# S x ahead of the values on TensorE, the score bias read from PSUM, value copies behind the exponentials, and the epsilon of the norms added on GpSimd

## The chip, the cores and the metric

The kernel runs on one core of a Trainium2 chip. The metric is the device time of one execution in microseconds (us). Five engines work at the same time: TensorE (PE; its weight loads are listed as PEld), VectorE (DVE), ScalarE (ACT), GpSimd (POOL) and SyncE (SP), which issues DMAs. Each has its own queue of instructions and takes them in order; between engines only semaphores set an order.

## The reference

There are 64 graphs of 128 nodes with 256 features, `x` [64, 128, 256] and `adj` [64, 128, 128] (about 6% nonzero, and the diagonal). Each graph passes two blocks, and each block ends in a residual and a norm over features without gain:

```python
H = (adj != 0)
w = adj[:, 0, :]                              # first row
Dn, Be = 1 / (H @ w), 1 / H.sum(axis=1)       # 0 where the sum is 0
def conv(x, W, b):
    return Dn * (H @ (Be * (H.T @ (x @ W.T)))) + b
h = layer_norm(relu(conv(x, W1, b1)), gamma, beta)   # 512 wide
x = layernorm(x + conv(h, W2, b2) + x)
q, k, v = x @ Wq.T + bq, x @ Wk.T + bk, x @ Wv.T + bv
p = adj * exp(q @ k.T)
x = layernorm(x + (p / p.sum(axis=2)) @ v)
```

## The kernel before

**Tiling.** Two graphs make a pair, and there are 32 pairs. Every tile has 128 partitions (the nodes, or 128 features) and both graphs side by side. The node matrix S = H Be H^T is built once for a pair (`node_matrix`) and used in both convolutions, so that a convolution is S x (`sx`), then times W1 (`out1`); or S h (`sh`), then times W2 (`out2`). The two convolutions' dense products, the score product's weights and the values are computed in three passes (`three_passes`): each operand is split into a high part, copied by ScalarE, and a low part, the difference, made by VectorE (`split_sx`, `split_sh`, `split_x1T`: tiles `sx_hi`, `sx_lo` and so on). The small products (S, S x, S h, the scores, the attention) run in plain float32.

**Rounds.** Every engine runs the same software pipeline, written out by hand: `iteration(p)` is one round, in which pair p gets its S and its S x, pair p-1 its first convolution, pair p-2 the norm of h and the second convolution, pair p-3 its norm (x1), z, values and scores, pair p-4 its attention, pair p-5 its last norm and its output. The order in the rounds' code is the order of the queue. Rounds 8 to 27 run in a loop of four rounds (`over_pairs`), the others are unrolled, and the last ones (the drain) have less and less to do.

**TensorE's round** (L436 to L450): `sh` for both graphs, x1 transposed, attention, `out2` of graph 1, `out1` of graphs 1 and 0, `out2` of graph 0, S, z, values, S x, scores. All accumulators stand in eight PSUM banks: S and S x share one, `out1` and the attention share two (`b_att = b_out1`), the second convolution has two, x1T, z and the scores share `b_attn`, and the values have two (`b_val`). So a product waits for its inputs and also for the readers of what stood in its bank: `out1` waits for `y_pre_ready` (L360), since `y_pre` is computed from the attention's banks.

**The score bias.** The values' weights carry one more column (column D of `wvT`), so that x1 times it gives the key side of the bias of the scores. `copy_values` (ScalarE, L567) copies D+1 columns of each bank of values into `val`; column D+1 of `val` is a constant 1, which makes the attention product give the row sums too. `score_bias` (VectorE, L801) adds a constant to column D of `val` and writes `r_bias`, which `exponential` (ScalarE, L575) uses as its bias. GpSimd's `weigh` multiplies the exponentials `e_mat` by `adjT` and gives `pT`, which the attention waits for.

**The norms.** For each of the three norms VectorE computes statistics (`bn_stats`) and moments (`bn_aggr` into `ln_mv`), adds epsilon (`ln_ve`), and GpSimd raises `ln_ve` to the power -0.5 (`rsqrt`, L922, `ln_rstd`). For h VectorE then makes `ln1_shift` and ScalarE `h_norm`; for x1 VectorE subtracts and scales (`normalise_x1`, L783, tile `x1`, in the rows `x`); for y GpSimd makes `ln_neg` and `ln_shift`, and ScalarE writes `y` (`normalise_y`). Names that differ in a number only stand as one in the rows: `ln_mv` is `ln1_mv`, `ln2_mv` or `ln3_mv`.

Of the kernel before, what the change touches and what calls it, by code (L numbers as in the profile page):

```python
# [33 lines left out]
P = 128  # L34
G = 2
# [35 lines left out]
def build(nc, x, adj, w1, b1, gamma, beta, w2, b2, wq_w, wq_b, wk_w, wk_b, wv_w, wv_b, out):  # L71
# [27 lines left out]
    with ExitStack() as ctx:  # L99
# [33 lines left out]
        zero_row = sb("zero_row", [P, G])  # L133

# [163 lines left out]
        def _(pe):  # L298
# [137 lines left out]
            def iteration(p):  # L436
                sh(p.back(2), 1)
                sh(p.back(2), 0)
                x1_transposed(p.back(3))
                attention(p.back(4))  # L440
                out2(p.back(2), 1)
                out1(p.back(1), 1)
                out1(p.back(1), 0)
                out2(p.back(2), 0)
                node_matrix(p)
                z_transposed(p.back(3))
                values(p.back(3))
                sx(p, 0)
                sx(p, 1)
                scores(p.back(3))  # L450
# [3 lines left out]
            pe.wait_ge(consts_set, 4)  # L454
# [20 lines left out]
        def _(act):  # L475
# [91 lines left out]
            def copy_values(p):  # L567
                if p.exists():
                    wait(act, att_done, p.back(1).number + 1)
                    wait(act, val_done, p.number + 1)  # L570
                    for g in range(G):
                        last = act.activation(val[:, g, 0:D + 1], b_val[g][:, 0:D + 1], ACT.Copy)  # L572
                    last.then_inc(val_copied, 1)
# [22 lines left out]
            def iteration(p):  # L596
# [3 lines left out]
                split_sx(p.back(1))  # L600
# [9 lines left out]
                copy_values(p.back(3))  # L610
# [18 lines left out]
            copy_s(pair(2))  # L629
            over_pairs(act, iteration, start=3, end=PAIRS + 2)  # L630

            exponential(pair(PAIRS - 2))
            split_x1T(pair(PAIRS - 1))
# [3 lines left out]
            copy_values(pair(PAIRS - 1))  # L637
# [4 lines left out]
        def _(dve):  # L642
# [33 lines left out]
            def split_wvT():  # L676
# [6 lines left out]
                dve.wait_ge(consts_set, 4)  # L683
# [32 lines left out]
            ln1 = (h_relu, relu_done, ln1_stats, stats1, ln1_mv, mv1, ln1_ve, ve1, EPS, rstd1)  # L716
            ln2 = (u, u_ready, ln2_stats, stats2, ln2_mv, mv2, ln2_ve, ve2, EPS / 4, rstd2)
            ln3 = (y_pre, y_pre_ready, ln3_stats, stats3, ln3_mv, mv3, ln3_ve, ve3, EPS, shift3)
# [7 lines left out]
            def moments_can_start(p, ln):  # L726

                stats_done, taken = ln[3], ln[9]
# [5 lines left out]
            def moments(p, ln):  # L734

                stats, mv, mv_done, ve, ve_done, eps = ln[2], ln[4], ln[5], ln[6], ln[7], ln[8]
                if p.exists():
                    for g in range(G):
                        last = dve.bn_aggr(mv[:, g, :], stats[:, g, :])
                    last.then_inc(mv_done, 1)  # L740
                    wait(dve, mv_done, p.number + 1)
                    dve.tensor_scalar(ve[:, :], mv[:, :, 1], eps, None, ALU.add).then_inc(ve_done, 1)  # L742
# [58 lines left out]
            def score_bias(p):  # L801
                if p.exists():
                    wait(dve, exp_done, p.back(1).number + 1)
                    wait(dve, val_copied, p.number + 1)
                    dve.tensor_scalar(r_bias[:, :], val[:, :, D], bqbk, None, ALU.add).then_inc(r_ready, 1)
# [13 lines left out]
            def iteration(p):  # L819
# [12 lines left out]
                moments_can_start(p.back(5), ln3)  # L832
                score_bias(p.back(4))
                moments(p.back(5), ln3)
                node_weights(p.back(1))
                normalise_x1(p.back(3))
                split_sx(p.back(1))
# [56 lines left out]
        def _(pool):  # L894
# [6 lines left out]
            pool.memset(val[:, :, D + 1:D + 2], 1.0).then_inc(consts_set, 1)  # L901
# [20 lines left out]
            def rsqrt(p, ve, ve_done, rstd, rstd_done):  # L922

                wait(pool, ve_done, p.number + 1)
# [29 lines left out]
            def rstd_of_h(p):  # L954
                if p.exists():
                    for g in range(G):
                        wait(pool, h_ready[g], p.back(1).number + 1)
                    rsqrt(p, ln1_ve, ve1, ln1_rstd, rstd1)

            def rstd_of_x1(p):  # L960
                if p.exists():
                    wait(pool, x1_ready, p.back(1).number + 1)
                    rsqrt(p, ln2_ve, ve2, ln2_rstd, rstd2)

            def rstd_of_y(p):
                if p.exists():
                    wait(pool, y_ready, p.back(1).number + 1)
                    rsqrt(p, ln3_ve, ve3, ln3_rstd, rstd3)
# [33 lines left out]
            pool.wait_ge(consts_set, 4)  # L1002
# [51 lines left out]
```

## Time and profile before

| what | value |
|---|---|
| median of 3 runs | 494.2 us (494.12 to 494.89) |
| profiled execution, its own time | 494.53 us |
| its span, first to last instruction | 492.7 us |
| mean granted TensorE clock | 0.983 of full speed |
| TensorE busy, matmuls and weight loads | 464.0 us (94%), 431.9 us (88%) |
| VectorE busy | 382.4 us (78%) |
| GpSimd busy | 287.7 us (58%) |
| ScalarE busy | 277.9 us (56%) |
| DMA | 27.90 MB, mean 57 GB/s |

Matmuls are pipelined, and the profile models their ends, so that one lasts about twice as long in a row as the next one's start is away; a busy TensorE is not one at its peak. In a row of the timeline several instructions of one form that follow each other are merged (x2, x8), the first number is the start in us from the span's start and the second the time to the last one's end. What stands in brackets is the idle time of the engine before the row and what ended it.

### The profile page before, as it was taken

To read this page: it belongs to the slowest core of one execution; us is meant where nothing else is said; L and a number is where in the kernel's file an instruction comes from. 1 tells how busy PE (TensorE), PEld (TensorE's weight loads), DVE (VectorE), ACT (ScalarE), POOL (GpSimd) and SP (SyncE) were. 2 spreads that over 40 slices of the span, in tenths; PEclk is the share of its full clock that TensorE was granted. 3 is DMA by queue.
4 is the path that set the end of the run, shared out by engine and by line. 5 is a ranking of instruction groups with operands and counts; after the bars stand their busy time and mean duration, and the time that the engine had idled before them with its cause. 6 is when DMAs were issued, how large, how long until landed. Compare 5 with 4: busy or idle time off the path is not lost.

```text
span 492.7 us, 11659 instructions
## 1 busy us (share of the span) xinstructions
PE 464.0 (94%) x3364; PEld 431.9 (88%) x3364; DVE 382.4 (78%) x1294; ACT 277.9 (56%) x584; POOL 287.7 (58%) x428
## 2 busy tenths in 40 slices
PE   3787999999999999999999999999999999999981
PEld 2687999999999999999999999999999999999870
DVE  2667788888888788887888888888888888887742
ACT  2334466555565665556656655566566555665642
POOL 2235556656675566566765666667566556676532
PEclk9988999999999999999999999999999999999995
DMA  8211010112212102111211021212111111110001
GB/s 260 102 45 43 3 50 23 59 65 65 67 65 65 32 34 64 64 64 64 64 64 34 31 64 64 64 64 64 59 33 36 64 65 54 55 35 33 21 23 43
DMA packets 19966, 27.90 MB, mean 57 GB/s; under 512 B 2528, under 2 KB 10976, under 8 KB 19936
## 3 DMA queue, kind: packets, MB, share of 16 engines
q1 hardware_dynamic: 19296, 26.75, 16.7%
q10 hardware_dynamic: 576, 0.79, 0.5%
q8 instruction: 14, 0.23, 0.2%
q14 instruction: 16, 0.13, 0.1%
q0 software_dynamic: 64, 0.00, 0.0%
HBM read 19.14 MB, written 8.39 MB: 56 GB/s over the span
## 4 chain that ended last, share of the span: by engine, by line
PE 86%; DVE 2%; issue 2%; ACT 1%; POOL 0%; ACTq 0%; DVEq 0%; POOLq 0%
PE bank L300 19%; PE bank L301 18%; PE bank L302 18%; PE bank L371 11%; PE bank L433 6%; PE bank L423 5%; PE bank L350 5%; PE bank L390 3%; PE bank L341 3%; DVE x L789 0%; POOL ln_rstd L925 0%; DVE y_pre L816 0%; DVE sh_lo L772 0%; ACT h_norm L533 0%; ACT val L572 0%
## 5 line engine op out<-in xcount | busy, mean ns | idle before, releaser
L925 POOL TENSOR_TENSOR ln_rstd<-ln_ve,neg_half 128x2 f32<-128x2 f32 x96 | 69.8, 727 | 132.1 <-DVE ln_ve L742 132.1
L526 ACT ACTIVATE h_relu<-h_pre 128x512 f32<-128x512 f32 x64 | 40.4, 632 | 115.5 <-DVE h_pre L757 115.1
L300 PE MATMUL bank<-w2g_hi,sh_hi 128*128 128x256 f32 x256 | 74.6, 291 | 1.1 <-DVE sh_lo L772 1.1
L302 PE MATMUL bank<-w2g_hi,sh_lo 128*128 128x256 f32 x256 | 72.1, 282 | 0.0
L301 PE MATMUL bank<-w2g_lo,sh_hi 128*128 128x256 f32 x256 | 72.1, 282 | 0.0
L371 PE MATMUL bank<-s_mat,h_norm 128*128 128x128 f32 x512 | 66.1, 284 | 5.1 <-ACT h_norm L533 5.1
L371 PEld LDWEIGHTS bank<-s_mat,h_norm 128*128 128x128 f32 x512 | 62.6, 200 | 6.2 <-issue 5.0
L300 PEld LDWEIGHTS bank<-w2g_hi,sh_hi 128*128 128x128 f32 x256 | 48.1, 188 | 9.5 <-issue 7.8
L757 DVE SCALAR_TENSOR_TENSOR h_pre<-bank,dn,b_rows 128x512 f32<-128x512 f32 x64 | 47.7, 747 | 6.8 <-PE bank L302 4.1
L300 PE MATMUL bank<-w1T_hi,sx_hi 128*128 128x512 f32 x128 | 52.1, 407 | 0.2 <-DVE y_pre L816 0.2
L302 PE MATMUL bank<-w1T_hi,sx_lo 128*128 128x512 f32 x128 | 50.4, 394 | 0.0
L301 PE MATMUL bank<-w1T_lo,sx_hi 128*128 128x512 f32 x128 | 50.2, 392 | 0.0
L533 ACT ACTIVATE h_norm<-h_relu,ln_shift,ln_rstd 128x512 f32<-128x512 f32 x64 | 48.5, 809 | 3.0 <-DVE ln_shift L765 2.9
L301 PEld LDWEIGHTS bank<-w2g_lo,sh_hi 128*128 128x128 f32 x256 | 48.2, 188 | 1.5
L302 PEld LDWEIGHTS bank<-w2g_hi,sh_lo 128*128 128x128 f32 x256 | 48.2, 188 | 0.0
L563 ACT ACTIVATE zT<-bank,small 128x256 f32<-128x256 f32 x64 | 26.8, 470 | 35.2 <-PE bank L302 35.2
L772 DVE TENSOR_TENSOR sh_lo<-bank,sh_hi 128x512 fp32r<-128x512 f32 x64 | 43.8, 684 | 2.6 <-ACT sh_hi L540 2.6
L952 POOL TENSOR_TENSOR resid<-x_in,beta_term 128x512 f32<-128x512 f32 x32 | 41.2, 1289 | 5.3 <-POOL beta_term L943 4.7
L724 DVE BATCH_NORM_STATS2 ln_stats<-h_relu 128x6 f32<-128x512 f32 x64 | 43.7, 683 | 0.5 <-ACT h_relu L526 0.5
L979 POOL TENSOR_TENSOR x_bv<-x,bv_rows 128x512 f32<-128x512 f32 x32 | 41.4, 1295 | 3.1 <-DVE y_pre L816 3.1
L540 ACT ACTIVATE sh_hi<-bank 128x512 fp32r<-128x512 f32 x64 | 39.1, 611 | 4.1 <-PE bank L371 3.9
L919 POOL TENSOR_TENSOR hb<-hT,be 128x256 f32<-128x256 f32 x32 | 19.6, 614 | 36.8 <-DVE be L700 36.8
(97 smaller groups left out, 1277.3 us busy)
## 6 DMA issues: line engine op xcount, KB each, us to landing
x_in<-in_x_dram SPq DMA_DIRECT2D x32, 256.0 KB, 2.7
out_dram<-y SPq DMA_DIRECT2D x32, 256.0 KB, 2.1
adj_in<-in_adj_dram SPq DMA_DIRECT2D x32, 128.0 KB, 2.7
adjT<-in_adj_dram SPq DMA_DIRECT2D x32, 128.0 KB, 2.5
w1T<-in_L_gnn_W_dram SPq DMA_DIRECT2D x1, 512.0 KB, 5.6
w2T<-in_L_gnn_W_dram ACTq DMA_DIRECT2D x1, 512.0 KB, 6.0
wvT<-in_L_gnn_Wv_w_dram ACTq DMA_DIRECT2D x1, 256.0 KB, 6.7
wq_nat<-in_L_gnn_Wq_w_dram SPq DMA_DIRECT2D x1, 256.0 KB, 6.6
```

The costliest lines, as they stand in the source:

```text
L300: pe.matmul(psum, hi, r_hi, start=start, stop=False)
L301: pe.matmul(psum, hi, r_lo, start=False, stop=False)
L302: return pe.matmul(psum, lo, r_hi, start=False, stop=stop)
L371: last = pe.matmul(b_conv2[g][:, hc * C:(hc + 1) * C], h_norm[:, g, hc * P:(hc + 1) * P], s_mat[:, p.slot, g, 0:C], start=True, stop=True)
L526: act.activation(h_relu[:, g, :], h_pre[:, g, :], ACT.Relu).then_inc(relu_done[g], 1)
L533: act.activation(h_norm[:, g, :], h_relu[:, g, :], ACT.Identity, scale=ln1_rstd[:, g:g + 1], bias=ln1_shift[:, g:g + 1]).then_inc(h_ready[ ...
L724: dve.bn_stats(stats[:, g, :], src[:, g, :]).then_inc(stats_done[g], 1)
L757: dve.scalar_tensor_tensor(h_pre[:, g, :], b_out1[g][:, :], dn[:, p.slot, g:g + 1], b1_rows[:, :], ALU.mult, ALU.add).then_inc(pre1_done[g ...
L772: dve.tensor_tensor(sh_lo[:, g], b_conv2[g][:, :].rearrange("p (c n) -> p c n", c=HC), sh_hi[:, g].bitcast(F32), ALU.subtract).then_inc(sh ...
L925: pool.tensor_tensor(rstd[:, :], ve[:, :], neg_half[:, :], ALU.pow).then_inc(rstd_done, 1)
L952: pool.tensor_tensor(resid[:, p.slot], x_in[:, p.slot], beta_term[:, :, :], ALU.add).then_inc(resid_ready, 1)
L979: pool.tensor_tensor(x1_bv[:, :, :], x1[:, :, :], bv_rows[:, :].unsqueeze(1).to_broadcast([P, G, D]), ALU.add).then_inc(x1_bv_ready, 1)
```

## The change

The diff has four parts.

- TensorE: in `iteration`, `values` goes from before the two `sx` to behind them.
- ScalarE: `copy_values` moves from the round's end (for pair p-3) to behind `exponential` (for pair p-4), copies D columns and no longer column D, and waits for `r_ready`; `split_sx` takes the place at the round's end, for pair p and no longer for p-1 in the next round.
- VectorE: `score_bias` waits for the values' matmuls (`val_done`) and reads column D from the two banks, one instruction for each graph; `split_sx` goes ahead of the moments of y, and these ahead of `score_bias`; the addition of epsilon is gone.
- GpSimd: `rsqrt` first adds epsilon, from two new constant tiles, and then waits for its own addition. The two constant columns of `val` are set once.

```diff
@@ TensorE, iteration @@
                 z_transposed(p.back(3))
-                values(p.back(3))
                 sx(p, 0)
                 sx(p, 1)
+                values(p.back(3))
                 scores(p.back(3))
@@ ScalarE @@
             def copy_values(p):
                 if p.exists():
                     wait(act, att_done, p.back(1).number + 1)
+                    wait(act, r_ready, p.number + 1)
                     wait(act, val_done, p.number + 1)
                     for g in range(G):
-                        last = act.activation(val[:, g, 0:D + 1], b_val[g][:, 0:D + 1], ACT.Copy)
+                        last = act.activation(val[:, g, 0:D], b_val[g][:, 0:D], ACT.Copy)
                     last.then_inc(val_copied, 1)
...
                 exponential(p.back(4))
-                split_sx(p.back(1))
+                copy_values(p.back(4))
                 split_sh(p.back(2), 1)
...
                 copy_s(p)
                 copy_zT(p.back(3))
-                copy_values(p.back(3))
+                split_sx(p)
...
             copy_s(pair(2))
+            split_sx(pair(2))
             over_pairs(act, iteration, start=3, end=PAIRS + 2)

             exponential(pair(PAIRS - 2))
+            copy_values(pair(PAIRS - 2))
             split_x1T(pair(PAIRS - 1))
...
             copy_zT(pair(PAIRS - 1))
-            copy_values(pair(PAIRS - 1))
@@ VectorE @@
                     for g in range(G):
                         last = dve.bn_aggr(mv[:, g, :], stats[:, g, :])
                     last.then_inc(mv_done, 1)
-                    wait(dve, mv_done, p.number + 1)
-                    dve.tensor_scalar(ve[:, :], mv[:, :, 1], eps, None, ALU.add).then_inc(ve_done, 1)
...
             def score_bias(p):
                 if p.exists():
                     wait(dve, exp_done, p.back(1).number + 1)
-                    wait(dve, val_copied, p.number + 1)
-                    dve.tensor_scalar(r_bias[:, :], val[:, :, D], bqbk, None, ALU.add).then_inc(r_ready, 1)
+                    wait(dve, val_done, p.number + 1)
+                    for g in range(G):
+                        last = dve.tensor_scalar(r_bias[:, g:g + 1], b_val[g][:, D:D + 1], bqbk, None, ALU.add)
+                    last.then_inc(r_ready, 1)
...
                 moments(p.back(3), ln2)
                 moments_can_start(p.back(5), ln3)
+                split_sx(p.back(1))
+                moments(p.back(5), ln3)
                 score_bias(p.back(4))
-                moments(p.back(5), ln3)
                 node_weights(p.back(1))
                 normalise_x1(p.back(3))
-                split_sx(p.back(1))
                 split_sh(p.back(2), 1)
@@ GpSimd @@
-            pool.memset(val[:, :, D + 1:D + 2], 1.0).then_inc(consts_set, 1)
+            pool.memset(eps_row[:, :], EPS).then_inc(consts_set, 1)
+            pool.memset(eps_quarter[:, :], EPS / 4).then_inc(consts_set, 1)
+            pool.memset(val[:, :, D:D + 2], 1.0).then_inc(consts_set, 1)
...
-            def rsqrt(p, ve, ve_done, rstd, rstd_done):
-
+            def rsqrt(p, mv, mv_done, eps, ve, ve_done, rstd, rstd_done):
+
+                wait(pool, mv_done, p.number + 1)
+                pool.tensor_tensor(ve[:, :], mv[:, :, 1], eps, ALU.add).then_inc(ve_done, 1)
                 wait(pool, ve_done, p.number + 1)
                 pool.tensor_tensor(rstd[:, :], ve[:, :], neg_half[:, :], ALU.pow).then_inc(rstd_done, 1)
```

The order on ScalarE around the end of a round in the unrolled part, before (`zT` ends the work for z, `h_norm` begins the next round):

```order
L511 ACTIVATE s_mat<-bank 128x260
L563 ACTIVATE zT<-bank,small 128x256 x2
L572 ACTIVATE val<-bank 128x257 x2
L533 ACTIVATE h_norm<-h_relu,ln_shift,ln_rstd 128x512 x2
L581 ACTIVATE e_mat<-bank,r_bias 128x128 x2
L519 ACTIVATE sx_hi<-bank 128x512
L540 ACTIVATE sh_hi<-bank 128x512
L592 ACTIVATE y<-y_pre,ln_shift,ln_rstd 128x256 x2
L540 ACTIVATE sh_hi<-bank 128x512
L548 ACTIVATE x1T_hi<-bank 128x512
```

And now:

```order
L513 ACTIVATE s_mat<-bank 128x260
L565 ACTIVATE zT<-bank,small 128x256 x2
L521 ACTIVATE sx_hi<-bank 128x512
L535 ACTIVATE h_norm<-h_relu,ln_shift,ln_rstd 128x512 x2
L584 ACTIVATE e_mat<-bank,r_bias 128x128 x2
L575 ACTIVATE val<-bank 128x256 x2
L542 ACTIVATE sh_hi<-bank 128x512
L595 ACTIVATE y<-y_pre,ln_shift,ln_rstd 128x256 x2
L542 ACTIVATE sh_hi<-bank 128x512
L550 ACTIVATE x1T_hi<-bank 128x512
```

`sx_hi` and `val` have changed places: `sx_hi` stands at the round's end, the value copies behind the exponentials `e_mat`.

VectorE in the middle of a round, from the shift of h to the low part of S h, before:

```order
L765 SCALAR_TENSOR_TENSOR ln_shift<-ln_mv,ln_rstd 128x2
L739 BN_AGGR ln_mv<-ln_stats 128x2 x2
L742 TENSOR_SCALAR ln_ve<-ln_mv 128x2
L805 TENSOR_SCALAR r_bias<-val,small 128x2
L739 BN_AGGR ln_mv<-ln_stats 128x2 x2
L742 TENSOR_SCALAR ln_ve<-ln_mv 128x2
L707 TENSOR_SCALAR dn_safe<-s_mat 128x2
L710 RECIPROCAL dn_rec<-dn_safe 128x2
L712 SCALAR_TENSOR_TENSOR dn<-s_mat,dn_rec 128x2
L789 TENSOR_SCALAR x<-u,ln_mv,ln_rstd 128x256 x2
L749 TENSOR_TENSOR sx_lo<-bank,sx_hi 128x512
L772 TENSOR_TENSOR sh_lo<-bank,sh_hi 128x512
```

And now:

```order
L767 SCALAR_TENSOR_TENSOR ln_shift<-ln_mv,ln_rstd 128x2
L743 BN_AGGR ln_mv<-ln_stats 128x2 x2
L751 TENSOR_TENSOR sx_lo<-bank,sx_hi 128x512
L743 BN_AGGR ln_mv<-ln_stats 128x2 x2
L808 TENSOR_SCALAR r_bias<-bank,small 128x1 x2
L711 TENSOR_SCALAR dn_safe<-s_mat 128x2
L714 RECIPROCAL dn_rec<-dn_safe 128x2
L716 SCALAR_TENSOR_TENSOR dn<-s_mat,dn_rec 128x2
L791 TENSOR_SCALAR x<-u,ln_mv,ln_rstd 128x256 x2
L774 TENSOR_TENSOR sh_lo<-bank,sh_hi 128x512
```

`sx_lo` has gone from behind `x` to ahead of the moments of y, which come ahead of `r_bias`, and the three rows `ln_ve` are gone (two of them stand in this piece).

VectorE in the last rounds of the drain, from the last but one pair's `y_pre` to the last pair's reciprocals, before:

```order
L816 SCALAR_TENSOR_TENSOR y_pre<-bank,den_rec,x_bv 128x256 x2
L724 BN_STATS ln_stats<-y_pre 128x6 x2
L805 TENSOR_SCALAR r_bias<-val,small 128x2
L739 BN_AGGR ln_mv<-ln_stats 128x2 x2
L742 TENSOR_SCALAR ln_ve<-ln_mv 128x2
L811 RECIPROCAL den_rec<-bank 128x1 x2
```

And now:

```order
L820 SCALAR_TENSOR_TENSOR y_pre<-bank,den_rec,x_bv 128x256 x2
L728 BN_STATS ln_stats<-y_pre 128x6 x2
L743 BN_AGGR ln_mv<-ln_stats 128x2 x2
L808 TENSOR_SCALAR r_bias<-bank,small 128x1 x2
L815 RECIPROCAL den_rec<-bank 128x1 x2
```

The moments of y stand ahead of `r_bias`.

## Rows read from the trace of the kernel before

**Rows 1.** Chain of work that ended last, in order of time: start, us, what

```profile
110.32 1.95 PE bank L371 x16
...
251.65 1.79 PE bank L371 x16
...
265.63 1.79 PE bank L371 x16
...
336.05 2.01 PE bank L371 x16
```

**Rows 2.** Timeline of one round, TensorE's matmuls and weight loads

```profile
253.71 1.04 PE L433 MATMUL bank<-val,pT 128*128 128x258 f32 x4
...
254.56 0.19 PEld L300 LDWEIGHTS bank<-w2g_hi,sh_hi 128*128 128x128 f32 x1 [0.22 <-issue]
...
256.12 0.47 PE L300 MATMUL bank<-w1T_hi,sx_hi 128*128 128x512 f32 x1
```

**Rows 3.** The same timeline, VectorE

```profile
250.76 0.23 DVE L805 TENSOR_SCALAR r_bias<-val,small 128x2 f32<-128x2 f32 x1 [0.58 <-ACT val L572]
...
251.82 0.73 DVE L789 TENSOR_SCALAR x<-u,ln_mv,ln_rstd 128x256 f32<-128x256 f32 x2
...
253.15 0.69 DVE L749 TENSOR_TENSOR sx_lo<-bank,sx_hi 128x512 fp32r<-128x512 f32 x1 [0.59 <-ACT sx_hi L519]
...
253.76 0.68 DVE L772 TENSOR_TENSOR sh_lo<-bank,sh_hi 128x512 fp32r<-128x512 f32 x1
...
254.78 0.23 DVE L811 RECIPROCAL den_rec<-bank 128x1 f32<-128x1 f32 x2 [0.34 <-PE bank L433]
...
255.10 0.88 DVE L816 SCALAR_TENSOR_TENSOR y_pre<-bank,den_rec,x_bv 128x256 f32<-128x256 f32 x2
```

**Rows 4.** The same timeline, ScalarE and GpSimd

```profile
251.92 0.62 ACT L581 ACTIVATE e_mat<-bank,r_bias 128x128 f32<-128x128 f32 x2
...
252.14 0.20 POOL L969 TENSOR_TENSOR ln_neg<-zero_row,ln_mv 128x2 f32<-128x2 f32 x1
...
252.42 0.60 ACT L519 ACTIVATE sx_hi<-bank 128x512 fp32r<-128x512 f32 x1
...
252.67 0.73 POOL L987 TENSOR_TENSOR pT<-adjT,e_mat 128x256 f32<-128x256 f32 x1
...
252.89 0.62 ACT L540 ACTIVATE sh_hi<-bank 128x512 fp32r<-128x512 f32 x1
```

**Rows 5.** The same timeline, second half of the round, several engines

```profile
261.02 0.39 ACT L511 ACTIVATE s_mat<-bank 128x260 f32<-128x260 f32 x1 [0.28 <-PE bank L341]
...
262.24 0.28 PE L300 MATMUL bank<-wvT_hi,x1T_hi 128*128 128x258 f32 x1
...
262.50 0.84 ACT L563 ACTIVATE zT<-bank,small 128x256 f32<-128x256 f32 x2 [1.09 <-PE bank L302]
...
263.64 0.16 DVE L765 SCALAR_TENSOR_TENSOR ln_shift<-ln_mv,ln_rstd 128x2 f32<-128x2 f32 x1
...
263.68 1.05 PE L350 MATMUL bank<-s_mat,x_in 128*128 128x128 f32 x8
...
264.49 0.81 ACT L533 ACTIVATE h_norm<-h_relu,ln_shift,ln_rstd 128x512 f32<-128x512 f32 x1
```

**Rows 6.** Timeline, ScalarE, where the loop of four rounds branches back

```profile
278.08 0.66 ACT L572 ACTIVATE val<-bank 128x257 f32<-128x257 f32 x2 [0.62 <-PE bank L302]
...
278.79 1.52 ACT L533 ACTIVATE h_norm<-h_relu,ln_shift,ln_rstd 128x512 f32<-128x512 f32 x2
```

**Rows 7.** Timeline of the drain, VectorE, ScalarE and GpSimd

```profile
480.46 0.23 DVE L805 TENSOR_SCALAR r_bias<-val,small 128x2 f32<-128x2 f32 x1 [1.53 <-ACT val L572]
...
480.77 0.62 ACT L581 ACTIVATE e_mat<-bank,r_bias 128x128 f32<-128x128 f32 x2 [0.45 <-DVE r_bias L805]
...
482.34 0.73 POOL L987 TENSOR_TENSOR pT<-adjT,e_mat 128x256 f32<-128x256 f32 x1
```

**Rows 8.** Timeline of the filling phase, VectorE

```profile
39.14 2.91 DVE L789 TENSOR_SCALAR x<-u,ln_mv,ln_rstd 128x256 f32<-128x256 f32 x2 [0.34 <-POOL ln_rstd L925]
```

More of the change, by code:

```diff
@@ L133, in build @@
         zero_row = sb("zero_row", [P, G])
+        eps_row = sb("eps_row", [P, G])
+        eps_quarter = sb("eps_quarter", [P, G])
         x_in = sb("x_in", [P, RING, G, D])
@@ L446, in iteration @@
                 z_transposed(p.back(3))
-                values(p.back(3))
                 sx(p, 0)
                 sx(p, 1)
+                values(p.back(3))
                 scores(p.back(3))
             beta_w2()
-            pe.wait_ge(consts_set, 4)
+            pe.wait_ge(consts_set, 6)
             node_matrix(pair(0))
@@ L682, in split_wvT @@
                                   ALU.subtract).then_inc(wvT_lo_ready, 1)
-                dve.wait_ge(consts_set, 4)
+                dve.wait_ge(consts_set, 6)
                 for t in (wvT_hi, wvT_lo):
@@ L713, in node_weights @@
                                              ALU.mult).then_inc(dn_ready, 1)
-            ln1 = (h_relu, relu_done, ln1_stats, stats1, ln1_mv, mv1, ln1_ve, ve1, EPS, rstd1)
-            ln2 = (u, u_ready, ln2_stats, stats2, ln2_mv, mv2, ln2_ve, ve2, EPS / 4, rstd2)
-            ln3 = (y_pre, y_pre_ready, ln3_stats, stats3, ln3_mv, mv3, ln3_ve, ve3, EPS, shift3)
+            ln1 = (h_relu, relu_done, ln1_stats, stats1, ln1_mv, mv1, rstd1)
+            ln2 = (u, u_ready, ln2_stats, stats2, ln2_mv, mv2, rstd2)
+            ln3 = (y_pre, y_pre_ready, ln3_stats, stats3, ln3_mv, mv3, shift3)
             def statistics(p, ln, g):
@@ L726, in moments_can_start @@
             def moments_can_start(p, ln):
-                stats_done, taken = ln[3], ln[9]
+                stats_done, taken = ln[3], ln[6]
                 if p.exists():
@@ L734, in moments @@
             def moments(p, ln):
-                stats, mv, mv_done, ve, ve_done, eps = ln[2], ln[4], ln[5], ln[6], ln[7], ln[8]
+                stats, mv, mv_done = ln[2], ln[4], ln[5]
                 if p.exists():
@@ L957, in rstd_of_h @@
                         wait(pool, h_ready[g], p.back(1).number + 1)
-                    rsqrt(p, ln1_ve, ve1, ln1_rstd, rstd1)
+                    rsqrt(p, ln1_mv, mv1, eps_row[:, :], ln1_ve, ve1, ln1_rstd, rstd1)
             def rstd_of_x1(p):
@@ L962, in rstd_of_x1 @@
                     wait(pool, x1_ready, p.back(1).number + 1)
-                    rsqrt(p, ln2_ve, ve2, ln2_rstd, rstd2)
+                    rsqrt(p, ln2_mv, mv2, eps_quarter[:, :], ln2_ve, ve2, ln2_rstd, rstd2)
             def rstd_of_y(p):
@@ L967, in rstd_of_y @@
                     wait(pool, y_ready, p.back(1).number + 1)
-                    rsqrt(p, ln3_ve, ve3, ln3_rstd, rstd3)
+                    rsqrt(p, ln3_mv, mv3, eps_row[:, :], ln3_ve, ve3, ln3_rstd, rstd3)
                     pool.tensor_tensor(ln3_neg[:, :], zero_row[:, :], ln3_mv[:, :, 0], ALU.subtract).then_inc(neg3, 1)
@@ L1000, in iteration @@
                 degree_term(p.back(1))
-            pool.wait_ge(consts_set, 4)
+            pool.wait_ge(consts_set, 6)
             iteration(pair(0))
```

## The prediction

> **What bounds the kernel now.** I read the chain of work that ended last first, because the page gives TensorE 94% of the span and the other engines 78% at most. The rows of S x h in that chain [rows 1] show the rhythm: in the middle of the kernel a round (one pair of graphs) begins at 251.65 us and the next at 265.63, so a round is 13.98 us, and the chain runs through TensorE's blocks with almost nothing between them. Work that is moved on another engine can only pay where TensorE stands still, so I looked next, in the timeline of one round, for the places where it does.
>
> There are two kinds. The first is in every round. The attention product begins at 253.71, `out2` has its first weight load at 254.56 after 0.22 us idle, and `out1` begins at 256.12 [rows 2]. VectorE's rows say why [rows 3]: `sh_lo` ends at 254.44 and `out2` follows 0.12 later; the last `y_pre` ends at 255.98 and `out1`, which reuses the attention's banks, follows 0.14 later. Of the 0.22 idle at the weight loads about half is covered by the products still running, so I put the loss ahead of `out2` at 0.1. Its twelve products, nearly as wide as the twelve of the values (262.24 to 263.68, 1.44 us, [rows 5]), would let `out1` begin at 254.56 + 1.44 = 256.00; it begins 0.1 later. Together 0.2 us a round.
>
> The second kind comes once in four rounds, where the engines branch back in their loop. The row of S x h is then longer: 1.95 at 110.32, 2.01 at 336.05, five such rows in all, where the others have 1.79 [rows 1]. ScalarE's rows of one of them [rows 6] show the value copies at 278.08 to 278.74 and `h_norm` right behind, at 278.79: TensorE waits there for ScalarE, and ScalarE has been held by the value copies, which could not begin before TensorE had finished the values.
>
> **S x moved ahead of the values.** The matmuls stay the same in number and size, so TensorE's own time doesn't change. Values begin at 262.24 and S x at 263.68 [rows 5], so S x moves forward by 1.44 us, and it must now be met by its input: `s_mat` is copied by 261.41 [rows 5], 0.83 us before 262.24. That cover hides the move; if it were gone, each missing 0.1 us would cost 0.1 us in each of some 29 rounds. Its row is 1.05 long, of which the last record's modelled end runs into the next block, so S x ends at 263.1 to 263.3. ScalarE's z copies end at 263.34 [rows 5], so `sx_hi` can start at about 263.4 and end at 264.0 (0.60 us, [rows 4]). Before, ScalarE was busy with the value copies from 263.94 to 264.60. The values and the scores end together where they ended before.
>
> **What this frees on ScalarE.** `h_norm` starts at 264.49 [rows 5], tied to the value copies. Its other input, `ln1_shift`, is there at 263.80 [rows 5]. With `sx_hi` done at 264.0 it can start 0.4 us earlier, which nobody needs in an ordinary round, but which is more than the 0.22 us that TensorE waits in the five long rows. So those go: 0.16 + 4 x 0.23, 1.1 us in total. I expect the loop's branch on ScalarE to stay, inside this slack.
>
> **Value copies behind the exponentials.** They take the place that `sx_hi` had: 0.66 us for two copies [rows 6] in place of 0.60 [rows 4]. So `sh_hi` comes at best as early as before, at most about 0.1 later. On VectorE `sx_lo` (0.69, and 0.59 of waiting for ScalarE ahead of it, [rows 3]) leaves its place between `x1` and `sh_lo`. `sh_hi` ends at 253.51 [rows 4]; `sh_lo` began at 253.76 and can now begin at about 253.65. `out2` begins up to 0.1 us earlier. Here I asked what is late next: `y_pre`. Its chain starts at the end of the attention matmuls: `den_rec` at 254.78 stood idle 0.34 us for them [rows 3], so VectorE was already early there, and `y_pre` ends at 255.98 whatever `sh_lo` does. So the wait ahead of `out2` turns into a wait ahead of `out1`, and an ordinary round stays at 13.98: I cost this at 0 and keep a gain of 0.08 us (the loss of 0.1, rounded down for its handover) x 20 rounds for the range.
>
> **Score bias from PSUM.** `r_bias` waited 0.58 us for ScalarE's value copies [rows 3]. Now it reads the bank, as two instructions of one column. The two reciprocals of one PSUM column take 0.23 us together [rows 3], which is the price I use; `r_bias` took 0.23 as one instruction. But `e_mat` starts at 251.92 because `h_norm` and the scores end just before it, not because of `r_bias`, done at 250.99. In an ordinary round this is worth nothing to TensorE. It matters for VectorE, which no longer stands still.
>
> **Epsilon on GpSimd.** VectorE loses three small instructions a round, GpSimd gains three. A small addition of GpSimd is its `ln_neg`, 0.20 us [rows 4]. A handover costs 0.13 us, as from `sx_hi`'s end at 253.02 to `sx_lo` at 253.15. VectorE's own addition and handover fitted in about 0.2 us, GpSimd's needs 0.33, so each chain from moments to reciprocal root becomes about 0.13 us longer. What hides it: for the norm of y, the moments no longer stand behind `r_bias` and its wait, which gives back about as much. Its consumer is `weigh`: `pT` ends at 253.40 and attention begins at 253.71 [rows 2, 4], so with a handover of 0.13 there are 0.18 us to spare. Bounds: from 0.1 better to 0.26 worse (two additions on the queue, none given back).
>
> **Start and end.** In the drain TensorE waits for single chains. VectorE stood idle 1.53 us before `r_bias` at 480.46 with the moments of y queued behind it, and GpSimd's `pT` at 482.34 came late because the root of those moments went ahead of it, although `e_mat` was done at 481.39 [rows 7]. With the moments ahead of `score_bias` (the order of VectorE's last rounds shows it) this root is over early, `pT` can start 0.13 after `e_mat`, and the last attention gains 0.7 to 0.8 us. Against it stand the additions on GpSimd: 0.13 for the very last norm, and another 0 to 0.3 in the rounds before. I take -0.5 (bounds -0.8 and +0.2). In the filling phase `x1` was slow, 2.91 us for a pair that takes 0.73 elsewhere [rows 3, 8], and `sx_lo` and `sh_lo` stood behind it. Now `sx_lo` is ahead of it: 0.69 less waiting for `out2`, 0.26 to 0.4 more from two longer root chains. I take -0.2 (bounds -0.4 and +0.3).
>
> **Sum.** -1.1 (loop rounds) - 0.5 (drain) - 0.2 (start) + 0 (ordinary rounds) = -1.8 us. The profiled execution took 494.53 for a span of 492.7; it becomes 492.7. It lies 0.33 above the median of the runs, 494.2, so I predict 492.4.
>
> **Rival: both waits go.** If `y_pre` is not what holds `out1`, the 0.08 us ahead of `out2` are saved in some 20 rounds: 1.6 more, 490.8. Against it speaks VectorE's idle time before `den_rec`. Chance 0.08.
>
> **Rival: the freed time is taken back.** The long rows could come from ScalarE's own branch at the loop's end rather than from the copies, since the value copies end only 0.05 before `h_norm` in [rows 6]; then `h_norm` is late as before, and the additions in the drain eat the 0.7. That is also how the change would fail to do what it says: VectorE waits less, and nothing that TensorE waits for comes sooner. About 494.0. Chance 0.18.
>
> **Rival, slower: GpSimd becomes late for attention.** If the three additions and their handovers push `pT` back by 0.26, it misses TensorE by 0.26 - 0.18 = 0.08, and by up to 0.15 with the queue's own waiting; it decides from 0.18 on. Over 28 rounds that is 2.2 to 4.2 us, taken from a gain of 1.8: 494.6 to 496.6, about 495.6. For it speaks that three roots stand in a row on GpSimd ahead of `weigh`; against it that the moments of y come earlier. Chance 0.13.
>
> **Rival, slower: `x1` meets `pT`.** The pair of `x1` took 2.91 us at 39.14 [rows 8] and 0.73 at 251.82 [rows 3]. In the slow case GpSimd was in its long additions over whole tiles, in the other only in instructions of two columns; `x1` ends at 252.55 and `pT` starts at 252.67. If `x1` moves back by over 0.1 us, its second half is held for about `pT`'s 0.73 and the transposes, and `sh_lo` behind, come 0.15 us or so late: 28 x 0.15 - 1.8 = +2.4, 496.6. I expect `x1` earlier by about 0.2, as two waits ahead of it are gone. Chance 0.05. The Trainium skill names the cause of such holding: by "GPSIMD Engine Reference", section Specifications, GpSimd's SBUF interfaces are shared with VectorE and contend with instructions of VectorE in a 2-port mode, and by "VectorE: DVE Perf Modes", section "Mode 2×_2P", a float32 `tensor_scalar` within SBUF is one. By that rule, the trace agrees at 39.14, and moving three additions to GpSimd puts more of them beside `x1`.
>
> **How the numbers follow.** Forecast 0.50 (its own range 491.8 to 493.2), both waits 0.08, taken back 0.18, GpSimd late 0.13, `x1` 0.05, and 0.06 for things I don't see, on both sides. A measurement of this kernel can tell about 0.2%, 1 us, from no change. Faster: 0.50 + 0.08 + 0.02 = 0.60. Same: the 0.18 and the small end of GpSimd being late, 0.21. Slower 0.19. The range reaches from both waits gone, 490.7, to the smaller half of the late `pT`, 495.2.
>
> **What would show it.** Right: S x begins about 1.4 us after z; no S x h row of the chain is longer than 1.79 in the loop; `out1` still begins 0.14 after `y_pre`, and a round stays at 13.98; `pT` ends over 0.15 before attention; the last `pT` follows `e_mat` directly. Wrong: a TensorE wait ahead of attention or of S x, or ordinary rounds that become shorter (then `y_pre` was no bound) or longer.

## The result, and the profile after

| | kernel before | kernel after |
|---|---|---|
| median of the runs | 494.5 us (494.12 to 495.66, 4 runs) | 489.3 us (488.94 to 490.11, 4 runs) |
| profiled execution: own time, span | 494.53, 492.7 us | 489.08, 486.9 us |
| mean granted TensorE clock | 0.983 | 0.985 |

The ratio is 0.989 (95% interval 0.987 to 0.992): 5.2 us faster, where 1.8 was forecast, and 489.3 lies below the range (490.7). The direction was right and the size was not.

One round after, in the timeline (start, us, engine, line, out<-in; in brackets the idle time before the row). S x h comes first, then the rows that answer to [rows 2, 3, 4]:

```profile
262.91 1.95 PE L373 MATMUL bank<-s_mat,h_norm 128*128 128x128 f32 x16
263.16 0.73 DVE L791 TENSOR_SCALAR x<-u,ln_mv,ln_rstd 128x256 f32<-128x256 f32 x2
263.71 0.66 ACT L575 ACTIVATE val<-bank 128x256 f32<-128x256 f32 x2
264.02 0.74 POOL L995 TENSOR_TENSOR pT<-adjT,e_mat 128x256 f32<-128x256 f32 x1
...
264.96 0.69 DVE L774 TENSOR_TENSOR sh_lo<-bank,sh_hi 128x512 fp32r<-128x512 f32 x1 [1.06 <-ACT sh_hi L542]
265.13 1.04 PE L435 MATMUL bank<-val,pT 128*128 128x258 f32 x4
...
265.82 0.47 PE L302 MATMUL bank<-w2g_hi,sh_hi 128*128 128x256 f32 x1
...
266.21 0.23 DVE L815 RECIPROCAL den_rec<-bank 128x1 f32<-128x1 f32 x2 [0.56 <-PE bank L435]
266.52 0.88 DVE L820 SCALAR_TENSOR_TENSOR y_pre<-bank,den_rec,x_bv 128x256 f32<-128x256 f32 x2
...
267.54 0.47 PE L302 MATMUL bank<-w1T_hi,sx_hi 128*128 128x512 f32 x1
...
273.64 1.05 PE L352 MATMUL bank<-s_mat,x_in 128*128 128x128 f32 x8
...
275.38 1.52 ACT L535 ACTIVATE h_norm<-h_relu,ln_shift,ln_rstd 128x512 f32<-128x512 f32 x2
...
275.97 1.05 PE L425 MATMUL bank<-x1T,zT 128*128 128x128 f32 x8
```

Counted from the start of S x h: `out2` begins 2.91 after it (265.82 - 262.91), where it was 3.10. The attention begins 2.22 after it in both kernels, and `out1` 4.63 after it in both, since `y_pre` ends at 267.40 and `out1` follows at 267.54, 0.14 later, as in [rows 2, 3]. `den_rec` now stands idle 0.56 for the attention (0.34 in [rows 3]): VectorE is earlier, and `y_pre` is not. So the wait ahead of `out2` has become a wait ahead of `out1`, as forecast.

The waits of VectorE grouped by what ended them, from 54 to 450 us, show the same for all rounds: total us, times, longest. Before:

```profile
DVE sx_lo L749 <- ACT sx_hi L519: 19.1, 29, 1.1
...
DVE r_bias L805 <- ACT val L572: 16.2, 28, 0.6
DVE den_rec L811 <- PE bank L433: 9.2, 27, 0.4
```

After:

```profile
DVE sh_lo L774 <- ACT sh_hi L542: 30.6, 29, 1.3
...
DVE den_rec L815 <- PE bank L435: 16.2, 29, 0.6
DVE ln_shift L767 <- POOL ln_rstd L933: 9.1, 28, 0.3
```

The waits for the value copies and for `sx_hi` are gone, 35 us of VectorE's time. They return as waits for `sh_hi` (30.6), for the attention (7 more) and for the reciprocal root of h's norm (9.1, where it was 0.3).

**Where the 5.8 us of the span went**, with the start of S x h in TensorE's timeline as the start of each round:

| stretch | before | after | difference | forecast |
|---|---|---|---|---|
| start to the third S x h | 54.19 | 53.91 | -0.28 | -0.2 |
| 29 rounds: late S x h rows [rows 1] | 1.1 | 0 | -1.1 | -1.1 |
| 29 rounds: other irregular rounds | 1.5 | 0 | -1.5 | none |
| 29 rounds: ordinary ones, each | 13.98 | 13.91 to 13.95 | -1.35 in all | 0 |
| last S x h to the end | 31.05 | 29.48 | -1.57 | -0.5 |

The 29 rounds took 407.46 us before and 403.51 after. After, all but the last, shorter one are between 13.91 and 13.95. Before, rounds of 14.29, 14.48, 14.25, 14.27 and 14.20 us and several of 14.1 stand between those of 13.98: 2.6 in all, of which the late S x h rows make 1.1.

**The irregular rounds.** Two of the waits that the forecast had missed, in VectorE's timeline before:

```profile
126.39 0.69 DVE L749 TENSOR_TENSOR sx_lo<-bank,sx_hi 128x512 fp32r<-128x512 f32 x1 [0.97 <-ACT sx_hi L519]
...
155.92 0.23 DVE L811 RECIPROCAL den_rec<-bank 128x1 f32<-128x1 f32 x2 [0.34 <-PE bank L433]
156.59 0.87 DVE L816 SCALAR_TENSOR_TENSOR y_pre<-bank,den_rec,x_bv 128x256 f32<-128x256 f32 x2 [0.44 <-DVE den_rec L811]
```

`y_pre` normally starts 0.32 after `den_rec` [rows 3], here 0.67 after it, with nothing to wait for. `sx_lo` is 0.38 late in the same way (0.97 of idle time against 0.59). The delays come back once in each pass of the loop of four rounds (`y_pre` at 212.9, 269.19, 325.53, 381.84, `sx_lo` at 182.98, 239.28, 295.64, 351.89), then 0.11 to 0.12 each. The later delays of `sx_lo` cost nothing (the round from 181.20 is 13.99 long). The two first delays and the four later ones of `y_pre` make about 1.2 of the 1.5. Counted from 0 in VectorE's instructions of the trace, waits and branches included, `sx_lo` is number 447 and `y_pre` number 575, 128 apart, and the queue of instruction transfers moves a packet of 8192 bytes within 1 us behind each first delay (at 127.06 and 157.5). This points not at what these instructions do but at where they stand in the stream.

**The drain.** VectorE, ScalarE, GpSimd and TensorE around the last attention, the rows that answer to [rows 7]:

```profile
475.67 0.34 DVE L808 TENSOR_SCALAR r_bias<-bank,small 128x1 f32<-128x1 f32 x2 [0.35 <-PE bank L304]
...
476.56 0.63 ACT L584 ACTIVATE e_mat<-bank,r_bias 128x128 f32<-128x128 f32 x2 [1.51 <-PE bank L425]
...
477.32 0.72 POOL L995 TENSOR_TENSOR pT<-adjT,e_mat 128x256 f32<-128x256 f32 x1 [0.15 <-issue]
...
478.15 1.11 PE L435 MATMUL bank<-val,pT 128*128 128x258 f32 x4 [1.70 <-ACT val L575]
```

And of before, the row of the same attention:

```profile
483.16 2.06 PE L433 MATMUL bank<-val,pT 128*128 128x258 f32 x4 [2.70 <-issue]
```

The last `pT` follows `e_mat` by 0.13 instead of 0.94, and `e_mat` begins 1.17 after the scores (475.39) instead of 1.37 (479.40, 480.77): 1.0 us. The attention itself took 1.11 instead of 2.06. The granted clock says why, in the table of stretches (us, busy us of the engines, granted clock, DMA share, GB/s), before and after:

```profile
482.00:486.00 4.00, 2.06 (x4) 1.17 (x4) 0.68 (x4) 1.09 (x2) 0.92 (x3) 0.56 0.17 66
```

```profile
477.00:479.50 2.50, 1.11 (x4) 0.68 (x4) 0.20 (x2) 1.71 (x5) 0.90 (x2) 1.00 0.00 0
```

Before, TensorE had stood idle 2.70 us, and the granted clock was 0.56 in the stretch, and 0.50 from 483.16 to 485.30, while the attention ran: the lower level of 1.2 GHz. After, it had stood idle 1.70 us and the attention ran at 1.00, the level of 2.4 GHz. That is another 0.95. Against both stands 0.4: behind the last S x h the attention begins 2.66 after it (460.08 - 457.42) instead of 2.32 and `out2` 0.41 later, since `pT` ends only at 459.98.

### The profile page after: what moved, and what is told of

It is laid out like the page before. It is cut to its first block and busy times, and to the rows that moved or that the text cites. A ratio compares the mean times of both kernels' runs of the same rounds, so it can differ in the third digit from the quotient of the medians.

```text
span 486.9 us, 11716 instructions
## 1 busy us (share of the span) xinstructions
PE 459.6 (94%) x3364; PEld 432.2 (89%) x3364; DVE 368.7 (76%) x1230; ACT 283.9 (58%) x584; POOL 306.0 (63%) x526
## 5 line engine op out<-in xcount | busy, mean ns | idle before, releaser
L302 PE MATMUL bank<-w2g_hi,sh_hi 128*128 128x256 f32 x256 | 77.4, 302 | 0.5 <-DVE sh_lo L774 0.5
L933 POOL TENSOR_TENSOR ln_rstd<-ln_ve,neg_half 128x2 f32<-128x2 f32 x96 | 68.0, 708 | 7.6
L931 POOL TENSOR_TENSOR ln_ve<-ln_mv,eps_row 128x2 f32<-128x2 f32 x64 | 13.1, 205 | 81.6 <-DVE ln_mv L743 81.5
```

Of the source, the lines that this page charges most:

```text
L302: pe.matmul(psum, hi, r_hi, start=start, stop=False)
L933: pool.tensor_tensor(rstd[:, :], ve[:, :], neg_half[:, :], ALU.pow).then_inc(rstd_done, 1)
```

## The experiments

Times are medians; the ratio is to the kernel before, run on the same chip (495.0, 495.5 and 495.3 us in the three groups of runs). "29 rounds" is the stretch from the third S x h to the last, 407.5 us before and 403.5 after. Of the theories named in the expectations of runs 1 to 3, A credits ScalarE's new order, B the order of VectorE's work (in run 1, `sx_lo` taken from ahead of `sh_lo`), and C the positions of the instructions in their streams. In run 3 the rival B says that padding changes nothing.

**1. `sx_lo` back behind `x`,** in the kernel after:

```diff
@@ VectorE, iteration @@
-                moments_can_start(p.back(5), ln3)
-                split_sx(p.back(1))
                 moments(p.back(5), ln3)
...
                 normalise_x1(p.back(3))
+                split_sx(p.back(1))
                 split_sh(p.back(2), 1)
```

(`moments_can_start` goes ahead of `shift_h`.)

> The changed kernel with VectorE's sx_lo back behind x1 (and the waits for the moments of y one step earlier). Theory A (what the result owes to ScalarE's new order, in which sx_hi is early, not to VectorE's): sx_lo still ends before sh_hi, so nothing changes: 489.3 +- 0.5, ordinary rounds 13.91 to 13.95. Rival B (taking sx_lo out of the stretch between x1 and sh_lo is what removed the irregular rounds): those come back, 0.1 to 0.3 us in one or two rounds of four and 0.3 to 0.6 in the first pass of the loop: +1.5 to +2.5 us.

Measured: 489.6 us, ratio 0.991 (0.989 to 0.993), 29 rounds 403.2. The rounds are as even as after. The place of `sx_lo` is worth nothing, and it is not what took the irregular rounds away: B is out. A and C both allow this result.

**2. The kernel before, padded:** seven idle `memset` of one column on VectorE and one idle copy on ScalarE ahead of the first round, nothing else.

```diff
+            for n in range(7):
+                dve.memset(spare[:, n:n + 1], 0.0)
             incidence(pair(0))
```

> The kernel before with seven idle memsets of one column added at VectorE's start and one small copy on ScalarE behind the first weights, both where the engine is idle. They do nothing but shift every later instruction of these two engines by 7 and 1 places. Theory C (the irregular gaps ahead of y_pre, sx_lo and the relu stand at fixed places in the instruction stream, 128 instructions apart, and cost only where that place falls on an instruction whose input is already there): the gaps of 0.12 us (0.36 in the first pass) move to instructions that wait anyway; y_pre no longer late in one round of four, 0.9 to 1.3 us faster than before, about 493.4. Rival B (they come from the work that VectorE has in this stretch, and only the new order removes them): same time as before, 494.5, and the same late y_pre.

Measured: 494.4 us, ratio 0.9985 (0.997 to 0.9998). The 29 rounds took 405.8, 1.65 less, though eight instructions were added. The late `y_pre` is gone from the round where it stood (VectorE, timeline):

```profile
156.32 0.23 DVE L815 RECIPROCAL den_rec<-bank 128x1 f32<-128x1 f32 x2 [0.34 <-PE bank L435]
156.64 0.88 DVE L820 SCALAR_TENSOR_TENSOR y_pre<-bank,den_rec,x_bv 128x256 f32<-128x256 f32 x2
```

A delay of 0.37 now falls on `dn_rec` at 97.31, whose round is no longer than before (14.09 against 14.07). Not all of the 1.65 comes from there. Some 0.4 come from the late S x h rows, whose copies stand where they stood. The same two places of the chain and of ScalarE's timeline as in [rows 1, 6], in this run:

```profile
335.44 1.90 PE bank L373 x16
```

```profile
277.67 0.66 ACT L574 ACTIVATE val<-bank 128x257 f32<-128x257 f32 x2 [0.60 <-PE bank L304]
278.26 1.52 ACT L535 ACTIVATE h_norm<-h_relu,ln_shift,ln_rstd 128x512 f32<-128x512 f32 x2
```

`h_norm` begins 0.59 behind the start of the copies, where it was 0.71, and the five rows last 1.90 to 1.96 instead of 1.95 to 2.03: 0.4 of their 1.1 us is gone. One idle copy had shifted ScalarE's stream. The whole kernel gained little, since its start took 0.8 longer, and its drain 0.9, with a stretch at a lower clock in it (0.55 from 477.5 to 480).

**3. The kernel after, padded:** five idle `memset` on VectorE, which should put a position of that kind on `y_pre`.

> The changed kernel with five idle memsets at VectorE's start, so that the place in the stream that now falls on the incidence falls on y_pre in one round of four. Theory C: y_pre is 0.36 us late in one round of the loop's first pass and 0.12 late in one round of each later pass: +0.8 us, about 490.1. Rival B: nothing, 489.3.

Measured: 492.7 us, ratio 0.995 (0.994 to 0.997), 29 rounds 406.1. The delay is where it was expected, at its first pass and in the loop:

```profile
129.36 0.88 DVE L822 SCALAR_TENSOR_TENSOR y_pre<-bank,den_rec,x_bv 128x256 f32<-128x256 f32 x2 [0.45 <-DVE den_rec L817]
...
185.45 0.87 DVE L822 SCALAR_TENSOR_TENSOR y_pre<-bank,den_rec,x_bv 128x256 f32<-128x256 f32 x2 [0.19 <-DVE den_rec L817]
```

So five instructions that do nothing bring the irregular rounds back, 0.37 + 4 x 0.12 in sum, and the positions are shown as their cause. The delayed instructions of runs 2 and 3 stand at numbers 319 and 447 of their streams, again 128 apart and in step with the 447 and 575 of the kernel before. The time was expected at 490.1 and came 2.6 higher. The ordinary rounds went from 13.93 to 13.99 here, some 1.7 us in all; why stays open. The start took 1.5 more (55.41), and there the granted clock differs: it was 0.51 from 24 to 31 us, against 0.76 in the kernel after.

**4. `y_pre` of graph 1 first,** in the kernel after. `out1` uses graph 1's bank first.

```diff
@@ VectorE, attention, the loop that writes y_pre @@
-                    for g in range(G):
+                    for g in reversed(range(G)):
                         wait(dve, den_ready[g], p.number + 1)
```

> The changed kernel with y_pre of graph 1 computed ahead of that of graph 0; out1 takes graph 1 first. If y_pre alone holds out1 (0.19 to 0.20 us a round in the trace of after), out1 begins directly behind out2 and each of 30 rounds is 0.19 shorter: -5.7 us, 483.6. Rival: the wait has another cause (the banks, or graph 0's y_pre holds graph 0's out1 instead): 489.3, or half of the gain.

Measured: 485.3 us, ratio 0.981 (0.979 to 0.983), 29 rounds 398.8. Every round is 13.77, and `out1` begins 4.51 after S x h, not 4.63. The `y_pre` that it needs is now the first of the pair. So `y_pre` was what held `out1`. The gain was expected at 5.7 us and is 4.0: `out1` came 0.12 earlier and not 0.19, and another 0.04 a round lies in its own products.

**5. The same edit in the kernel before.**

> The kernel before, with one edit: VectorE computes y_pre of graph 1 first, whose bank out1 needs first. Theory (y_pre pins out1, and sh_lo pins out2 by itself): the wait ahead of out1 goes, the wait of about 0.08 ahead of out2 stays, so a round is 13.85 to 13.90 instead of 13.98, and the long rounds of the before kernel stay or shrink; 28 x 0.11 = 3.1 less, a time of about 491.4 (ratio 0.993). The same edit in the kernel after gave rounds of 13.77, so the 0.1 between them would be what the change is worth to an ordinary round once y_pre no longer pins out1. Rival (the wait ahead of out2 belongs to the same cause): rounds of 13.77 here too, 488.5. Rival (y_pre late only because of the change): rounds of 13.98, 494.5.

Measured: 491.0 us, ratio 0.992 (0.991 to 0.994). Ordinary rounds are 13.87 and the wait ahead of `out2` is still there (TensorE's weight load and VectorE, timeline):

```profile
251.93 0.68 DVE L772 TENSOR_TENSOR sh_lo<-bank,sh_hi 128x512 fp32r<-128x512 f32 x1
252.73 0.19 PEld L300 LDWEIGHTS bank<-w2g_hi,sh_hi 128*128 128x128 f32 x1 [0.22 <-issue]
```

With `out1` freed, the change is worth 0.10 in each ordinary round (13.87 to 13.77), and 0.09 of it lies between the start of the attention and that of `out1`. That is near the 0.08 which the forecast gave to "both waits go", with its reason why it would not come while `y_pre` holds `out1`. With `out1` held this stretch is the same before and after.

**6. Values ahead of S x on TensorE,** in the kernel after: the two `sx` go behind `values` again, the rest stays.

> The changed kernel with TensorE's old order: values ahead of S x, all else as changed. If S x is what the new order of ScalarE hangs on, sx_hi ends some 1.4 us later, h_norm is behind it on ScalarE and S h waits about 0.8 us in every round: 28 x 0.8 = +22 us, about 511. Rival (TensorE's order is without effect by itself, the gain is the copies' and VectorE's): 489.3, within 1 us.

Measured: 523.9 us, ratio 1.059 (1.056 to 1.062). TensorE's waits, grouped, 54 to 450 us:

```profile
PEld bank L373 <- ACT h_norm L535: 16.8, 22, 0.8
PE bank L373 <- ACT h_norm L535: 16.4, 27, 0.8
...
PEld bank L435 <- issue: 7.0, 20, 0.4
```

S x h waits 0.84 a round for `h_norm`, which stands behind `sx_hi`. This was expected, with a time of 511. The attention waits another 0.38, which was not: `sx_lo`, 0.9 later, holds the moments of y behind it, and so two things meet on GpSimd:

```profile
281.75 0.73 POOL L933 TENSOR_TENSOR ln_rstd<-ln_ve,neg_half 128x2 f32<-128x2 f32 x1
282.40 0.20 POOL L977 TENSOR_TENSOR ln_neg<-zero_row,ln_mv 128x2 f32<-128x2 f32 x1
282.74 0.20 POOL L980 TENSOR_TENSOR ln_shift<-ln_neg,ln_rstd 128x2 f32<-128x2 f32 x1
282.89 0.74 POOL L995 TENSOR_TENSOR pT<-adjT,e_mat 128x256 f32<-128x256 f32 x1
```

`pT` ends 2.54 after S x h instead of 1.85. The rival "GpSimd becomes late for attention" is thus a real mechanism of this kernel, which the order on TensorE keeps off.

**7. S x ahead of the values alone,** in the kernel before: TensorE's part of the diff and no other.

> The kernel before, with TensorE's edit alone: S x ahead of the values, ScalarE's order as before, its value copies still ahead of h_norm. S x's eight products start over 0.89 (263.68 to 264.57), so the values end 0.89 later. Theory (the value copies carry h_norm with them, 0.17 between h_norm's end at 265.30 and S x h at 265.47): h_norm and S x h come 0.7 to 0.8 later in every ordinary round, rounds of about 14.7, 28 x 0.75 = 21 more, about 515 (ratio 1.042). Then the order on TensorE pays only together with the order on ScalarE. Rival (ScalarE's queue has the room to take it): rounds within 0.1 of 13.98, 494 to 498.

Measured: 520.6 us where 515 was expected, ratio 1.052 (1.050 to 1.054), rounds of 14.9. S x h waits 0.88 for `h_norm`, now behind the value copies (TensorE's waits, 54 to 450 us):

```profile
PE bank L371 <- ACT h_norm L533: 17.7, 27, 0.9
```

So TensorE's edit alone costs 25 us, and the rest of the change without it 28 (run 6): the two are one change. Whichever of `sx_hi` and `val` stands ahead of `h_norm` must have its product first.

**8. Epsilon on VectorE,** in the kernel after: the addition goes back behind `bn_aggr`, and `rsqrt` waits for it.

```diff
@@ VectorE, moments @@
                     last.then_inc(mv_done, 1)
+                    wait(dve, mv_done, p.number + 1)
+                    dve.tensor_scalar(ve[:, :], mv[:, :, 1], eps, None, ALU.add).then_inc(ve_done, 1)
@@ GpSimd, rsqrt @@
-                wait(pool, mv_done, p.number + 1)
-                pool.tensor_tensor(ve[:, :], mv[:, :, 1], eps, ALU.add).then_inc(ve_done, 1)
```

> The changed kernel with epsilon added on VectorE again. The attention of the third last round begins without its 0.4 us of waiting for pT, the last root comes 0.13 us earlier, ordinary rounds are the same, 13.9 to 14.0: -0.5 us, 488.8. Rival (taking the three additions from VectorE is what made rounds regular and shorter): +1 to +3 us.

Measured: 489.0 us, ratio 0.988 (0.986 to 0.991), which is 0.3 less than after and too little to be told apart. The drain is 0.5 shorter in the profile (29.0 from the last S x h to the end, 29.5 after): the wait for `pT` behind the last S x h is gone, as expected. In the loop it is the other way round. `pT` ends 0.24 before the attention instead of 0.38, and in three rounds the attention is 0.04 to 0.09 late. Moving the additions to GpSimd gained nothing in the sum.

**9. The last `weigh` held back,** in the kernel after: two idle additions over whole tiles on GpSimd, 1.26 us each, ahead of the last `pT`.

```diff
@@ GpSimd, drain @@
-            iteration(pair(PAIRS + 3))
+            add_value_bias(pair(PAIRS - 1))
+            rstd_of_y(pair(PAIRS - 2))
+            pool.tensor_tensor(spare[:, :, :], bw2_half[:, :].unsqueeze(1).to_broadcast([P, G, D]),
+                               b2_half[:, :].unsqueeze(1).to_broadcast([P, G, D]), ALU.add)
+            pool.tensor_tensor(spare2[:, :, :], bw2_half[:, :].unsqueeze(1).to_broadcast([P, G, D]),
+                               b2_half[:, :].unsqueeze(1).to_broadcast([P, G, D]), ALU.add)
+            weigh(pair(PAIRS - 1))
             iteration(pair(PAIRS + 4))
```

> The changed kernel with two idle additions over a whole tile on GpSimd ahead of the last pair's product with the adjacency, 1.0 to 1.3 us each. If the last attention was slow before because TensorE had stood idle and ran at its lower clock, it is slow again here: its row is 2.06 us and not 1.11, and the time is +3.3 us (2.4 of delay and 0.9 of clock). Rival (the clock has nothing to do with it): 1.11 us and +2.4 us.

Measured: 492.6 us, ratio 0.995 (0.994 to 0.997), span 490.0, 3.1 more than after. The attention begins 2.2 later and then meets the lower clock (stretches as above):

```profile
479.50:482.40 2.90, 2.04 (x4) 1.18 (x4) 0.00 (x0) 0.00 (x0) 0.76 (x2) 0.50 0.24 90
```

So idle time ahead of the last attention is paid for once as waiting and again in clock. But not each time: in runs 2 and 7 the last attention began 3.75 after the scores, as before, and `den_rec` followed 1.15 later, at full speed; before and in run 5 it followed 2.10 later. Executions of the kernel before scatter in the same way: in the three groups those with a mean granted clock of 0.987 took 493.5 to 494.5 us, and those with 0.979 to 0.981 took 495.2 to 496.3. Where in them the clock was low is not on record.

**10. The best version,** runs 4 and 8 together.

> The changed kernel with y_pre of graph 1 first and epsilon on VectorE. Both effects add: rounds of 13.77, and 0.5 us less in the drain: 484.8. Rival: with TensorE never waiting, VectorE's three additions delay something and rounds are longer than 13.77.

Measured: 484.6 us (483.4 to 485.5), ratio 0.979 (0.976 to 0.982). It is 4.7 us below the kernel after. Rounds are 13.77 but for three of 13.87 to 13.93, in which `pT` is late as in run 8: the rival named in the expectation, in a small form.

## Why the forecast was wrong in size

**What bounds the kernel.** Right, and too narrow. TensorE's chain was the thing to read, and there were the two kinds of waits that it names. But the forecast took the rows of one block of the chain, S x h, for all irregular rounds. A list of the rounds' lengths would have shown 2.6 us in excess of 13.98 each, where these rows make 1.1. The five S x h rows are gone, as forecast. That the copies alone held them was too strong: run 2 took 0.4 of their 1.1 us away with the copies in place, so something else on ScalarE had a part. The rows stand where its loop branches back, and no run tells the branch from its position in the stream. The rival "the freed time is taken back" had named the branch; its result did not come.

**The failed step is the sum.** Its term for the loop's rounds, -1.1, should have been -2.6. The other 1.5 hung for the most part (1.2) on the positions of `sx_lo` and `y_pre` in VectorE's stream. The change shifts the delays by removing and moving instructions, and they fall on instructions which have time to spare. That it helped is luck of the layout: run 2 took 1.65 us out of the rounds of the kernel before by padding alone, and run 3 put such waits back. Two more terms were mis-sized, the ordinary rounds (0, measured -1.35) and the drain (-0.5, measured -1.57).

**Ordinary rounds.** The mechanism was right: runs 4 and 5 show from both sides that `y_pre` holds `out1`, and what went ahead of `out2` came back ahead of `out1`. The 0 was not: nearly 0.05 a round, 1.35 in all. The forecast had said that shorter rounds would mean that `y_pre` was no bound; run 4 shows that it was one. About 0.03 a round lies between the S copy and the scores, the blocks whose order has changed. The rest is no larger than the scatter of `out1`'s twelve products, which start 229 ns apart on average in the ordinary rounds before and 227 to 231 after. What sets this spacing stays open. Run 3 moved ordinary rounds by 0.06 with idle instructions alone, so the 0.05 is not shown to be the change's own.

**The drain.** The mechanism was right (the root ahead of `pT`, the wait of `r_bias`), and the term mis-sized: 0.7 to 0.8 had been found and cut to 0.5 for the additions. Measured were 1.0 for the earlier `pT` and 0.95 for the clock, which the forecast had not looked at, less the 0.4 of the additions. Of the whole gain the 0.95 is the least certain part, as run 9 says.

**What is the change's own.** The late S x h rows (1.1, of which padding alone also gave 0.4), the earlier last `pT` (1.0) and the additions against it (0.4) make 1.7, close to the forecast's terms for them (1.6). The other 4.1 of the 5.8 us are positions (1.5), ordinary rounds (1.35), the clock (0.95) and the start (0.28), which padding or another execution can move as far. The two padded kernels of runs 2 and 3, measured side by side, are 1.7 us apart.

**Start, `sh_lo`, the two slower rivals.** The start's -0.28 meets the -0.2, but by luck: the start varies by 2.3 us between the profiled runs of these kernels (53.69 in run 8, 56.00 in run 7). `pT` ends 0.38 before the attention in the loop (0.31 before the change), so GpSimd is not late there. `x` takes 0.73 and ends 0.99 after S x h instead of 1.07, so it doesn't meet `pT`. The rule of the Trainium skill ("GPSIMD Engine Reference", Specifications) by which small additions on GpSimd beside `x` would hold it has no effect here that can be seen: in the round shown `ln_neg` and `ln_shift` run at 263.53 and 263.87, beside an `x` of 0.73. At 39 us, in the filling phase, the rule agrees with the traces, for additions over whole tiles. After, the pair takes 2.91 again (at 39.57) beside `beta_term` and `resid`. In run 8 it came later, as `beta_term` was ending, and only its second instruction was slow (1.36 of the 1.68); it ended at 42.21, 0.16 behind `resid` (VectorE and GpSimd, timeline):

```profile
40.53 1.68 DVE L793 TENSOR_SCALAR x<-u,ln_mv,ln_rstd 128x256 f32<-128x256 f32 x2
```

```profile
39.32 1.27 POOL L951 TENSOR_TENSOR beta_term<-beta_term,b_half 128x512 f32<-128x512 f32 x1
40.73 1.32 POOL L960 TENSOR_TENSOR resid<-x_in,beta_term 128x512 f32<-128x512 f32 x1
```

## What to carry to other kernels

List the lengths of all rounds before a sum is made, and explain each that differs: the rows of one block tell only of that block. When a wait goes, compute what pins the next block and look for the cheapest way to unpin it: here one reversed loop over two graphs was worth 4 us by itself, nearly as much as the whole change. Before a gain of a few us in 490 is credited to an edit, pad both kernels with idle instructions and see how far the time moves by that alone. In a drain, time that an engine stands idle can be paid for twice, the second time in TensorE's clock.

## What the runs showed of the hardware

Adding five or seven instructions that do nothing moved a delay of 0.35 to 0.38 us (first pass) and 0.11 to 0.12 us (each later pass of the loop) from one instruction of VectorE to another. The delayed ones stood at numbers 319, 447 and 575, 128 instructions apart, and an 8192-byte packet of the instruction queue came within 1 us behind each first delay. If such a packet holds 128 instructions, that is an estimated 64 bytes for each. The page of the kernel after has the queue's sums (packets, MB, share of 16 engines):

```profile
q14 instruction: 16, 0.13, 0.1%
```

The Trainium skill, "Advanced Engine Details and Errata", section ISA Cache, says that an engine's instructions are cached in two lines of 16 KB, 256 instructions each, a size that it calls configurable per engine. The runs agree that there are steps in the stream, but on VectorE they came every 128 instructions, half of that. That an engine waits there for its instructions to be fetched fits both and is not shown by itself. The effect makes 1 to 2 us in the rounds of versions of this kernel that differ in nothing else (1.65 in run 2, about 0.9 in run 3).

The lower clock did not come in every drain with the same idle time: after 2.70 us without a product it came in the kernel before and in run 5 (granted clock 0.50 during the attention in both), and not in runs 2 and 7. It can't be counted on in either direction, and here it made 0.95 us of a difference between two profiles.

A `tensor_scalar` of VectorE over a pair of tiles took 2.91 us beside GpSimd's additions over whole tiles and 0.73 beside its instructions of two columns.
